# Attention with a merged double norm, earlier weight requests and an earlier bank release; a small first table for the experts

**Trace summary.** The page is one execution under the profiler, slowest core; times in us unless marked ns, Lnnn a source line. Parts: engine busy times, 40 slices in busy tenths (PEclk is TensorE's granted clock), DMA queues, the critical chain, the costliest instruction groups (busy, mean ns, idle before and its releaser), DMA issues. The chain is left out here.

```text
span 1175.5 us, 21063 instructions
## 1 busy us (share of the span) xinstructions
PE 1026.4 (87%) x6998; PEld 823.4 (70%) x7000; DVE 765.5 (65%) x2208; ACT 623.1 (53%) x1549; POOL 398.8 (34%) x376
## 2 busy tenths in 40 slices
PE   5799999999988976699993699999999998779987
PEld 4567777777755545488883488888888886457866
DVE  6667767777643665255556876767677763647983
ACT  2178777777744741234341376776767664124322
POOL 6476666666542001000002243434343421010250
PEclk9999999999988995799997799999999999779998
DMA  4251121210014000454540000101010100001111
GB/s 147 66 181 33 33 56 47 54 46 2 2 40 166 2 1 1 92 122 101 117 93 5 19 7 31 30 19 36 22 36 13 37 5 2 0 1 29 53 41 37
DMA packets 27248, 53.57 MB, mean 46 GB/s; under 512 B 4565, under 2 KB 11797, under 8 KB 26788
## 3 DMA queue, kind: packets, MB, share of 16 engines
q1 hardware_dynamic: 27172, 52.60, 16.7%
HBM read 42.56 MB, written 1.63 MB: 38 GB/s over the span
## 5 line engine op out<-in xcount | busy, mean ns | idle before, releaser
L382 POOL TENSOR_TENSOR sb_a_P<-sb_a_P,sb_a_rec 128x512 f32<-128x512 f32 x128 | 130.3, 1042 | 107.3 <-DVE sb_a_rec L587 107.3
L464 ACT ACTIVATE sb_a_P<-sb_a_nS,sb_a_nm 128x257 f32<-128x257 f32 x256 | 128.2, 508 | 19.3 <-DVE sb_a_nm L576 19.0
L576 DVE CUSTOM_DVE_ANT_0 sb_a_nS<-a_pS,sb_a_mask,sb_a_nsink 128x256 f32<-128x256 f32 x256 | 107.7, 478 | 40.5 <-PE a_pS L700 40.5
L473 ACT COPY sb_xn<-a_pT 128x512 f32<-128x512 f32 x128 | 75.0, 586 | 83.6 <-PE a_pT L714 82.9
L1726 ACT ACTIVATE sb_a_t<-a_pp,sb_a_w 64x512 f32<-64x512 f32 x128 | 87.5, 684 | 24.4 <-PE a_pp L142 22.1
L142 PE MATMUL a_pp<-sb_x_high,sb_a_w_low 128*128 128x512 f32 x188 | 83.3, 443 | 10.6 <-DVE sb_a_t L1799 4.5
L142 PE MATMUL a_pY<-sb_a_wo_high,sb_a_OT_low 128*128 128x256 f32 x256 | 76.1, 297 | 15.0 <-DVE sb_a_OT_low L135 12.7
L714 PE MATMUL a_pT<-sb_ident,sb_a_P 128*128 128x128 f32 x512 | 82.0, 283 | 4.1 <-ACT sb_xn L473 4.1
L1797 DVE SCALAR_TENSOR_TENSOR sb_a_t<-a_pp,sb_a_w,sb_a_cs 128x512 f32<-128x512 f32 x64 | 47.7, 745 | 54.3 <-ACT sb_a_t L1726 54.3
L714 PEld LDWEIGHTS a_pT<-sb_ident,sb_a_P 128*128 128x128 f32 x512 | 55.3, 141 | 39.5 <-issue 32.2
L1669 POOL TENSOR_TENSOR sb_a_qT<-sb_a_t 128x512 f32<-128x512 f32 x32 | 41.5, 1297 | 118.3 <-DVE sb_a_t L1799 118.3
(11 more groups left out here) (365 smaller groups left out, 3069.6 us busy)
## 6 DMA issues: line engine op xcount, KB each, us to landing
sb_m_cw<-m_table SPq DMA_DIRECT2D x17, 512.0 KB
sb_a_kr<-sb_a_kall SPq DMA_DIRECT2D x56, 128.0 KB, 2.4
sb_f_w<-f_w SPq DMA_DIRECT2D x12, 384.0 KB, 3.2
sb_m_gu<-m_gu SPq DMA_DIRECT2D x17, 256.0 KB, 6.7
sb_a_w<-a_w SPq DMA_DIRECT2D x16, 257.0 KB, 2.7
sb_m_dn<-m_dn SPq DMA_DIRECT2D x17, 128.0 KB, 6.8
sb_a_w<-a_w SPq DMA_DIRECT2D x8, 259.0 KB, 2.8
sb_a_wo<-a_wo SPq DMA_DIRECT2D x8, 256.0 KB, 2.6
```

Source lines behind the costliest of these rows:

```text
L382: nc.gpsimd.tensor_tensor(part, part, rec[b % 2][:, h, :].rearrange("p (q o) -> p q o", o=1) .to_broadcast([P, 2, S]), ALU.mult).then_inc( ...
L464: out = nc.scalar.activation(Pm[b % 2][:, h, qt, 0:S + 1], nS[:, h, qt, 0:S + 1], ACT.Exp, bias=nm[b % 2][:, h, qt:qt + 1], scale=-1.0, ac ...
L473: nc.scalar.copy(PT[h], pT[:, :]).then_inc(PT_ready, 1)
L576: out = nc.vector.tensor_tensor_reduce(nS[:, h, qt, 0:S], pS[h][:, qt * S:(qt + 1) * S], wmask[:, qt, :], -1.0, nsink[par][:, h:h + 1], AL ...
```

**Starting point.**

| what | us |
|---|---|
| measured, median of 3 runs | 1176.79 (1170.7 to 1177.91) |
| the profiled execution's own time | 1177.25 |
| its span | 1175.5 |
| experts_0, request of the table (L1289) | 474.04 |
| its last product | 628.3 |
| attention_1, first statistics | 633.10 |
| one half's statistics of hn (L153 x4, L156 x4) | 1.40 + 0.38 |
| one half's scaling to hn (L168 x4) | 1.35 |
| first product with weights | 653.92 |
| first scores (L1920) | 672.66 |
| a GpSimd operation of 128 x 256 in the heads (L1657) | 0.73 |
| window 674.8 to 700: TensorE busy | 24.29 of 25.2 |
| window 700 to 900: TensorE busy | 190.53 of 200, granted clock 1.00 |
| window 633 to 653.9: TensorE, VectorE busy | 4.69, 20.55 of 20.9 |
| window 653.9 to 674.8: TensorE, VectorE busy | 13.49, 17.52 of 20.9 |

**Reference program.**

```python
x = x + _L0_ffn_ref(_layernorm(x))      # experts_0
x = x + _L1_attn_ref(_layernorm(x))     # attention_1

# in _L0_ffn_ref: 8 experts of 176 rows, and a shared one of 704
for e in range(E):
    gu = x @ gate_up_proj[e].T
    gate, up = (gu[:, :I_MOE], gu[:, I_MOE:])
    cur = jax.nn.silu(gate) * up @ down_proj[e].T
    out = out + cur * combine[:, e:e + 1]
out = out + jax.nn.sigmoid(x @ shared_gate_w.T) * shared

# in _L1_attn_ref: 16 heads of 128; h is the normed x, which is normed again
residual = h
mu = jnp.mean(h, axis=-1, keepdims=True)
var = jnp.mean(jnp.square(h - mu), axis=-1, keepdims=True)
x = (h - mu) * jax.lax.rsqrt(var + EPS) * ln_g + ln_b
q = rope(x @ wq.T + bq); k = rope(x @ wk.T + bk); v = x @ wv.T + bv
attn = softmax(where(causal, -inf, q k^T / sqrt(128)))
return (attn @ v) @ wo.T + bo + residual
```

**Modification.** In experts_0 the 13 x 1024 combine weights also go to a small DRAM array (`few`, 52 KB), from which the broadcasts of tiles 0 and 1 are read; the large table (572 KB) is written behind those, and the loop of requests starts when it has landed. In attention_1 the second norm is worked out from the first one's statistics: GpSimd computes 1/sqrt(v + eps) and 1/sqrt((v + eps) + eps v + eps^2) in one power, VectorE writes xn from x in two passes, ScalarE turns x into x + hn by one scale and one shift per row, and GpSimd adds bo, in place of two additions per tile on VectorE between the first rotations. The DMA queue requests the projection weights w of head h ahead of the output weights wo of the head before it. The bank of a q or k chunk is freed by the first operation of the rotation (`taken`) and no longer by the second (`roped`).

```diff
@@ -1247,6 +1247,7 @@
         pu = [k.ps(ctx, f"m0_pu{i}") for i in range(2)]
         acc = [k.ps(ctx, f"m0_acc{i}") for i in range(4)]
         table = nc.dram_tensor("m0_table", (M0_COLS, M0_PER, T), F32, kind="Internal").ap()
+        few = nc.dram_tensor("m0_few", (M0_COLS, T), F32, kind="Internal").ap()
 
         sem = lambda name: k.sem("m0_" + name)
         on_vector, on_gpsimd, on_tensor, on_scalar, lows_on_vector, x_split = \
@@ -1254,6 +1255,7 @@
         zero_set = sem("zero_set")
         gu_in, dn_in = [sem(f"gu_in{i}") for i in range(2)], [sem(f"dn_in{i}") for i in range(2)]
         cw_in = [sem(f"cw_in{i}") for i in range(2)]
+        few_out, second_cw = sem("few_out"), sem("second_cw")
         logits, lg_ready, routed, gates, comb_ready = (sem("logits"), sem("lg_ready"), sem("routed"),
                                                        sem("gates"), sem("comb_ready"))
         turnedC, combT_ready, table_out = sem("turnedC"), sem("combT_ready"), sem("table_out")
@@ -1286,8 +1288,13 @@
         def _(sp):
             sp.wait_ge(combT_ready, 2)
             spread_rows = combT[:, :].rearrange("e (o t) -> e o t", o=1).to_broadcast([M0_COLS, M0_PER, T])
+            sp.dma_start(few, combT[:, :]).then_inc(few_out, 16)
+            sp.wait_ge(few_out, 16)
+            of_first = M0_I - P
+            sp.dma_start(cw[0][:, :], few[0:1].to_broadcast([P, T])).then_inc(cw_in[0], 16)
+            sp.dma_start(cw[1][0:of_first, :], few[0:1].to_broadcast([of_first, T])).then_inc(cw_in[1], 16)
+            sp.dma_start(cw[1][of_first:P, :], few[1:2].to_broadcast([P - of_first, T])).then_inc(second_cw, 16)
             sp.dma_start(table, spread_rows).then_inc(table_out, 16)
-            sp.wait_ge(table_out, 16)
             rows = table.rearrange("e g t -> (e g) t")
 
             def weights_of(n, par):
@@ -1308,8 +1315,7 @@
                 g = rows[bass.ds(n * (P // M0_GRAN), P // M0_GRAN)]
                 return g.rearrange("(g o) t -> g o t", o=1).to_broadcast([P // M0_GRAN, M0_GRAN, T])
 
-            weights_of(0, 0)
-            weights_of(1, 1)
+            sp.wait_ge(table_out, 16)
             with sp.Fori(0, PAIRS) as i:
                 for s in range(2):
                     step(i * 2 + s, s)
@@ -1429,6 +1435,8 @@
 
             def times_combine(n, par):
                 dve.wait_ge(cw_in[par], arrivals(n, par, 0))
+                if early(n, 2) and n == 1:
+                    dve.wait_ge(second_cw, 16)
                 for h in range(2):
                     dve.wait_ge(up_done, 2 * n + h + 1)
                     if not early(n, 1):
@@ -1542,7 +1550,10 @@
         v = sb("v", [P, 2, NT, P])
         t1 = [sb(f"t1{i}", [P, 2, S]) for i in range(2)]
         t2 = [sb(f"t2{i}", [P, 2, S]) for i in range(2)]
-        hn = sb("hn", [P, NT, D])
+        spread2 = sb("spread2", [P, 2, NT])
+        root2 = sb("root2", [P, 2, NT])
+        grown = sb("grown", [P, NT])
+        shift = sb("shift", [P, NT])
         nS = [sb(f"nS{i}", [P, 3 * P]) for i in range(2)]
         nm = [sb(f"nm{i}", [P, 2]) for i in range(2)]
         Pm = [sb(f"Pm{i}", [P, 3 * P]) for i in range(2)]
@@ -1563,9 +1574,11 @@
         w_high, w_split, wo_high, wo_split, wv_high, wv_split = (sem("w_high"), sem("w_split"), sem("wo_high"),
                                                                  sem("wo_split"), sem("wv_high"), sem("wv_split"))
         swapped, OT_high, x_high = sem("swapped"), sem("OT_high"), sem("x_high")
-        ln, rstd_ready, h_ready, xn_ready = sem("ln"), sem("rstd_ready"), sem("h_ready"), sem("xn_ready")
+        ln, rstd_ready, centred, xn_ready = sem("ln"), sem("rstd_ready"), sem("centred"), sem("xn_ready")
         turned, xT_ready, based = sem("turned"), sem("xT_ready"), sem("based")
+        shifts, grown_x = sem("shifts"), sem("grown_x")
         proj, roped, chunk, v_ready = sem("proj"), sem("roped"), sem("chunk"), sem("v_ready")
+        taken = sem("taken")
         scored, maxed, probs, turnedP, PT_ready = (sem("scored"), sem("maxed"), sem("probs"),
                                                    sem("turnedP"), sem("PT_ready"))
         weighed, rec_ready = sem("weighed"), sem("rec_ready")
@@ -1634,23 +1647,48 @@
         @block.sync
         def _(sp):
             sp.dma_start(wo[1][:, :], src["a1_wo"][1]).then_inc(wo_in[1], 16)
-            with sp.Fori(0, (A1_H - 2) // 2) as i:
-                sp.wait_ge(wv_split, i * 2 + 2)
-                sp.dma_start(wv[:, :], src["a1_wv"][bass.ds(i + 1, 1)].rearrange("g p n -> p (g n)")).then_inc(wv_in, 16)
-                for s in range(2):
-                    h = i * 2 + (2 + s)
-                    sp.wait_ge(chunk, (h - 1) * 4)
-                    sp.dma_start(w[s][:, :], src["a1_w"][bass.ds(h, 1)].rearrange("g p n -> p (g n)"))\
-                        .then_inc(w_in[s], 16)
-                    sp.wait_ge(added, (h - 1) * A1_U)
-                    sp.dma_start(wo[s][:, :], src["a1_wo"][bass.ds(h, 1)].rearrange("g p n -> p (g n)"))\
-                        .then_inc(wo_in[s], 16)
+
+            def of_head(tile, name, h):
+                part = src[name][h] if isinstance(h, int) else src[name][bass.ds(h, 1)].rearrange("g p n -> p (g n)")
+                return sp.dma_start(tile[:, :], part)
+
+            def w_of(h, s):
+
+                sp.wait_ge(chunk, (h - 1) * 4)
+                of_head(w[s], "a1_w", h).then_inc(w_in[s], 16)
+
+            def wo_of(h, s):
+                sp.wait_ge(added, (h - 1) * A1_U)
+                of_head(wo[s], "a1_wo", h).then_inc(wo_in[s], 16)
+
+            def wv_of(pair):
+                sp.wait_ge(wv_split, pair * 2)
+                of_head(wv, "a1_wv", pair).then_inc(wv_in, 16)
+
+            w_of(2, 0)
+            with sp.Fori(0, (A1_H - 4) // 2) as i:
+                wv_of(i + 1)
+                w_of(i * 2 + 3, 1)
+                wo_of(i * 2 + 2, 0)
+                w_of(i * 2 + 4, 0)
+                wo_of(i * 2 + 3, 1)
+            wv_of(A1_H // 2 - 1)
+            w_of(A1_H - 1, 1)
+            wo_of(A1_H - 2, 0)
+            wo_of(A1_H - 1, 1)
 
         @block.gpsimd
         def _(pool):
             set_exponent(nc, k, rstd_ready)
-            for turn in range(2):
-                inverse_root(nc, pool, k, ln, rstd_ready, turn)
+            exponents = k.minus_half[:, :].rearrange("p (a n) -> p a n", a=2)
+            for half in range(2):
+                cols = slice(half * HALF, (half + 1) * HALF)
+                pool.wait_ge(ln, (half + 1) * 2 * HALF)
+                nc.gpsimd.tensor_scalar(spread2[:, 0, cols], k.mv[:, cols, 1], LN_EPS, None, ALU.add)
+                nc.gpsimd.tensor_scalar(spread2[:, 1, cols], k.mv[:, cols, 1], 1.0 + LN_EPS, LN_EPS * LN_EPS,
+                                        ALU.mult, ALU.add).then_inc(rstd_ready, 1)
+                pool.wait_ge(rstd_ready, root_ready(0, half) - 1)
+                nc.gpsimd.tensor_tensor(root2[:, :, cols], spread2[:, :, cols], exponents, ALU.pow).then_inc(rstd_ready, 1)
 
             def low(counter, n, whole, part, done, by=1):
                 pool.wait_ge(counter, n)
@@ -1687,6 +1725,9 @@
             w_low(1, 1)
             wo_low(0, 0)
             project(0, 0)
+            for t in range(NT):
+                pool.wait_ge(grown_x, t + 1)
+                nc.gpsimd.tensor_tensor(k.x[:, t, :], k.x[:, t, :], rows[:, 2, :], ALU.add).then_inc(based, 1)
             heads(pool, step)
 
         @block.scalar
@@ -1710,9 +1751,18 @@
             high_of(nc, wvs[0][:, :], wv[:, :]).then_inc(wv_high, 2)
             w_to_high(1, 1)
             wo_to_high(0, 0)
-            for j in (0, 2, 1, 3):
-                act.wait_ge(turned, (j % NH2) + 1)
-                high_of(nc, part_of(k.xs[0], j), turn_banks[j][:, :]).then_inc(x_high, 1)
+            def grow(half):
+
+                act.wait_ge(shifts, half + 1)
+                for t in range(half * HALF, (half + 1) * HALF):
+                    nc.scalar.activation(k.x[:, t, :], k.x[:, t, :], ACT.Identity, bias=shift[:, t:t + 1],
+                                         scale=grown[:, t:t + 1]).then_inc(grown_x, 1)
+
+            for half in range(2):
+                grow(half)
+                act.wait_ge(turned, half + 1)
+                for j in (half, 2 + half):
+                    high_of(nc, part_of(k.xs[0], j), turn_banks[j][:, :]).then_inc(x_high, 1)
 
             def swap(X, par, c):
 
@@ -1772,21 +1822,23 @@
                 row_stats(nc, dve, k, k.x, ln, 0, half)
             k.wait(dve, "a1")
             for half in range(2):
-                row_scale(nc, dve, k, k.x, hn, rstd_ready, 0, half, h_ready)
-                dve.wait_ge(h_ready, (half + 1) * HALF)
-                row_stats(nc, dve, k, hn, ln, 1, half)
+                dve.wait_ge(ln, (half + 1) * 2 * HALF)
+                for t in range(half * HALF, (half + 1) * HALF):
```

(28 more changed lines are left out.)

**After the run.** Run time went down by 1.5%.

| | before | after |
|---|---|---|
| measured, median us | 1175.5 (4 runs, 1170.7 to 1177.9) | 1156.74 (4 runs, 1155.68 to 1157.77) |
| profiled execution, span us | 1175.5 | 1153.9 |

The ratio after to before is 0.9845, with a 95% interval of 0.9811 to 0.9879. The predicted time was 1160 us, in a range of 1152 to 1169.

A forecast was written before the change was run, and what follows sets the result against it. TensorE at full granted clock was taken as the bound from 674.8 to 950 us; before that and ahead of the second expert tile, chains of small steps. Sum: 1176.8 + 0.5 - 9 - 8.5 = about 1160 us, range 1152 to 1169.

The forecast's parts named there:

- The heads: Heads of attention_1: ending TensorE's 7.4 us wait and most of its 4.2 us, less some reappearing idle time, gains 8.5 us.
- the requests: Heads of attention_1: requests ahead of the output weights end TensorE's 7.4 us wait for the low part of the outputs.
- The step on the release: Heads of attention_1: the earlier release ends most of TensorE's 4.2 us wait for the rotation to free a bank.
- The start of attention_1: First statistics to first maxima: maxima come near 667 to 668 instead of 674.77; 9 us gained in all.
- VectorE's chain from the first statistics to the first product: Start of attention_1: second statistics pass and plain scaling leave this chain, 6.1 us by the table, 5.5 counted.
- the additions of the base: Start of attention_1: VectorE waits for all eight on GpSimd before the first scores, at 0.73 us or more each.
- chunks which TensorE does ahead: Start of attention_1: TensorE will have done a chunk or two more by the first maxima, counted within the 9 us.
- The experts: Start of experts_0: nearly all of TensorE's 7.39 us could go, but the gain is eaten: +0.5 us, give or take 3.
- a wait for tile 2's weights: Start of experts_0: tile 2's weights, already last at 495.66, are requested only when the large table has landed.
- the bytes in front of those weights: Start of experts_0: the bytes ahead of tile 2's weights are the same and one round trip is added.

**Why the prediction was right in sum and wrong in some of its terms.**

Times of stretches below are read from one profile of each kernel, between two events of that profile; the time of the whole kernel is the median of its runs.

**The main cause: the order of the requests.** The change took the kernel from 1175.5 to 1156.74 us. With only the order of the weight requests put back it took 1170.45 us: 13.7 of the 18.8 us hang on that order (11.7 us by the stretches). In the heads of attention_1, between the first maxima and the last addition, the difference is 304.8 against 293.2 us. Before the change each request for projection weights stood in one in-order queue behind a request for output weights that had to wait for an earlier head; in a head looked at closely it went out 3.0 us ahead of its use. ScalarE, in order too, stood still for it 13 times, 33.1 us in all, and TensorE, which was busy for 95% of the time from 700 to 900 us, idled behind ScalarE's next operation. After it, weights are requested 16.7 us ahead, ScalarE's wait is gone, and TensorE is busy for 98% of that time. A pair of heads takes 36.6 to 36.9 us, and 38.3 to 39.1 us with the order alone put back.

**The heads, predicted 8.5 us, measured 9.7.** The prediction gave each part the wait that carries its name: 7.4 us, TensorE's wait for the low part of the outputs, to the requests, and most of 4.2 us, its wait for the rotation to free a bank, to the earlier release of the bank. That the requests end ScalarE's wait was right, but they were worth more: the order put back alone cost 11.6 us in the heads, of which TensorE's waits for the outputs show 7.8 (12.0 against 4.2 us up to the last head). The step on the release failed. With the release alone put back the heads took 295.1 us, 1.9 more, and the kernel 1158.86 us. The wait for the rotation was back, 0.25 to 0.46 us once per pair of heads, but a pair of heads took no longer (36.6 to 37.0 us, and 36.6 to 36.9 with the early release): with the early release TensorE waits 0.6 us per pair for the outputs instead. The 1.9 us were lost within 12 us of the first maxima, where TensorE waited 2.24 us in place of 1.64 for a rotation and then worked longer at half the granted clock. A wait listed under one name there was not the time to be won by ending it.

**The start of attention_1, predicted 9 us, measured 7.7, and 5.8 net.** Two steps were right. VectorE's chain from the first statistics to the first product was to lose 5.5 us, and lost 5.9 (20.8 to 14.9 us); the 6.1 us from which that was taken should read 6.3, as two halves of 1.40 + 0.38 + 1.35 us. And the additions of the base were to stand in front of the first maxima: eight of them took 5.55 us on GpSimd behind the last rotated chunk, VectorE waited 5.61 us for them, and taking them from between the rotations brought only 1.8 us more. The step that failed is that chunks which TensorE does ahead are worth time. It did two, and then had nothing to do for 3.37 and 1.64 us; the third chunk started 3.9 us after the first maxima, just as in the kernel with the old norms put back, which did those two chunks there, from 671.75 us on. Its granted clock had fallen to 1.2 GHz by then, and the heads took 293.2 us, against 291.3 with the old norms. So 1.9 of the 7.7 us are given back, 1.4 of them in the first products behind the idle times. The merged norms are worth 5.8 us by the stretches and 4.5 by the medians (1161.2 us without them). The low clock isn't new: with the old norms it lasted from about 661.6 to 671.4 us, but ahead of the first maxima, where VectorE sets the time; the change brought it behind them. On the clock the page "TensorE: Matmul & The Clock Gate" of the Trainium skill, section "Part 1: The HAM clock gate (the "warmup" mystery)", says that the rate has two levels and follows how busy the engine has been; the trace agrees, with 0.50 from 669 to 671 us, after those idle times, and 1.00 from 673 us on, when TensorE was busy again.

**The experts, predicted 0.5 us slower, measured 3.9 us faster.** This term had the wrong sign. The prediction saw rightly that the gain in front of the first down product (7.39 us of TensorE's wait) would be followed by a wait for tile 2's weights, and TensorE does wait 5.70 us there. It was wrong to price the bytes in front of those weights at one rate whatever their form: they came 15.7 us after the first request and not at 21.6 or later. The runs show two reasons. With the small table as the source, but the large one still sent first, the two broadcasts and the weights behind them took 7.0 us and not 12.2, for the same 1.28 MB. And the large table, which alone in the queue moved at 63 GB/s (474 to 483.4 us), went out while the broadcasts ran, at 151 GB/s for all of them (478 to 488.9 us). With the small table taken away the stretch is back at 154.3 us and the kernel takes 1159.74 us.

Why the broadcasts are quicker was not tested by a run that changes their form alone, so it stays open. The large table's broadcast has 8 rows as its outermost dimension, each repeated 16 times; the small one's has the 128 (or 48 and 80) partitions. The DMA engines' busy share fits a use of half of them in the first case, in the windows of the broadcasts before, and with the small table sent second (the column ahead of the last is the busy share of the 16 engines, the last GB/s):

```profile
483.40:495.60 12.20, 4.80 (x22) 4.10 (x21) 2.83 (x5) 1.22 (x2) 0.00 (x0) 0.75 0.53 126
```

```profile
482.60:489.50 6.90, 1.73 (x8) 1.15 (x7) 2.56 (x5) 1.22 (x2) 0.00 (x0) 0.90 0.68 190
```

The page "DMA: Bandwidth & Descriptors" of the Trainium skill, section "Why a DMA increments its semaphore by 16 and not by 1", has the rule behind such a reading: the number of engines a DMA uses is the largest up to 16 that divides its slowest dimension on both sides. By that rule the large table's broadcasts run on 8 engines and the small one's on 16; the busy shares agree with it, as 0.53 is near a half, and 0.68 is more than 8 of 16 engines can give, but don't prove it.

**The sum.** 0.5 - 9 - 8.5 = -17 us was forecast and -18.8 us measured, inside the range. By the stretches the change brought 21.3 us. The error of 4.4 us in the experts and of 1.2 in the heads went one way, that of 1.3 us at the start of attention_1 the other. The prediction was right in the total and in its largest mechanism, and wrong in the sign of one term, in the worth of the chunks done ahead and in the split of the heads; that the total came out so near is in part luck. The single parts put back cost, by the stretches, 11.7 (order), 5.8 (norms), 3.6 (table) and 2.5 us (release), together 23.6 us where all of them bring 21.3. So they overlap by some 2 us: with the old order and the old release the merged norms brought only 2.3 us from the first statistics to the last addition (342.3 against 344.6 us), and 5.8 with the new ones.

**What to carry to other kernels.**

In a queue that works in program order, a request waits for the conditions of every request ahead of it: sort the requests by when their data is needed, and look for the wait on the in-order engine that casts or copies them, even if that engine has time to spare (ScalarE was busy for 139.93 of the 200 us before). A wait of the busiest engine that one change ends can come back under another name, as here 0.4 us for the rotation became 0.6 us for the outputs; put one part back at a time, and compare the length of a whole period, before the sum is split by name. A head start for TensorE is worth nothing if a chain on another engine decides when it may go on, and here it cost a little, as the work behind the wait ran at the lower clock.

**What was not expected of the hardware.**

- The same 512 KB broadcasts ran at quite different speeds by the form of their source: two of them and 256 KB of weights took 7.0 us from 13 rows of 4 KB, and 12.2 us from the 143-row table.
- After idling for 3.37 and 1.64 us with three short transposes between, TensorE's granted clock was 0.50 (1.2 GHz) for about 3 us, though the mean of the whole stretch from 665.3 to 700 us reads 0.95: a short fall hides in a mean.
- What a low clock costs depends on who sets the time. Ahead of the first maxima of attention_1 it lasted about 10 us (661.6 to 671.4) in the kernel with the old norms put back and about 3 us (663.3 to 667) in the kernel before, and the stretch took 41.7 us in both; behind the first maxima 3 us of it cost 1.4 us.
- Unchanged code took 471.5 to 476.1 us up to experts_0's table, and 193.1 to 199.7 us behind attention_1, over eight executions. Differences under 1% were therefore read from stretches between marks.
